# Products with V turned round: V stationary in column tiles, sums transposed, queries sharing banks

### Which function is being tuned?

```python
q = (x @ Wq.T).reshape(b, nq, H, DH)          # H = 16, DH = 64 (16 in layers 0 and 3)
k = (context @ Wk.T).reshape(b, nk, H, DH)
v = (context @ Wv.T).reshape(b, nk, H, DH)
sim = jnp.einsum('bihd,bjhd->bhij', q, k) * SCALE
attn = jax.nn.softmax(sim, axis=-1)
out = jnp.einsum('bhij,bjhd->bihd', attn, v).reshape(b, nq, H * DH)
return out @ Wo.T + bo
```

### Which lines change?

In layers 0, 2 and 3 V becomes the stationary operand and the turned probabilities the moving one (112 columns), so that the sums come out transposed, with the head's width on the partitions. In layer 2 two heads, each 64 columns of the array, are issued alternately. In layers 0 and 3 four heads, each 32 columns, are; V is stored padded with zeros, 32 columns per head, and two heads that share a column tile's rows add into the same sums. The order of heads changes to fit this, eight turned heads are kept instead of two, and the projections use three PSUM banks instead of two. VectorE copies three of eight turned heads there instead of two of eight. The transposes of the sums go; in their place one over the row sum is spread and transposed by matmuls ("i"), copied, and multiplied with the sums on VectorE. Up to four query products share one bank: in layer 2 they are then evacuated by one instruction instead of four. GpSimd clears the padding at the start and before layer 3.

```diff
-        self.lag, self.NR = (3, 3) if self.stack else (2, 3) if self.halves else (2, 2)
+        self.lag, self.NR, self.NP = (3, 3, 8) if self.stack else (2, 3, 2) if self.halves else (2, 2, 2)
+        self.together = 4 if self.stack else 2 if self.halves else 1
+        self.banks = [5, 6, 7] if self.stack else [6, 7]
+        self.GB = len(self.banks)
+        self.QG = min(4, self.NO)
...
+    def on_vector(self, g):
+
+        return int(not self.stack or g % 8 in (1, 4, 7))
+
+    def head(self, g):
+
+        i = g % self.H
+        if self.stack:
+            return i // 8 * 8 + i % 4 * 2 + i // 4 % 2
+        return i
...
                 plan += [("scores", k) for k in pair if k < G]
+                if 2 * lag <= g < G + 2 * lag:
+                    plan.append(("pv", g - 2 * lag))
...
                 plan += [("turn", k - lag) for k in pair if lag <= k < G + lag]
-                plan += [("pv", k - 2 * lag) for k in pair if 2 * lag <= k < G + 2 * lag]
...
                 if kind == "q":
-                    for c in range(ND):
-                        m = pe.matmul(dst[:, 0:S], w[0][:, c, o * P:(o + 1) * P], xnT[:, c, b * S:(b + 1) * S],
-                                      start=(c == 0), stop=(c == ND - 1))
+                    for j in range(t.QG):
+                        for c in range(ND):
+                            m = pe.matmul(dst[:, j * S:(j + 1) * S], w[0][:, c, (o + j) * P:(o + j + 1) * P],
+                                          xnT[:, c, b * S:(b + 1) * S], start=(c == 0), stop=(c == ND - 1))
...
-                        m = pe.transpose(dst[:, j * S:(j + 1) * S], on[:, (o + j) * P:(o + j + 1) * P],
-                                         ident[0:S, 0:S])
+                        pe.wait_ge(t.chain, t.ch0 + t.prep + (b + 1) * t.NC)
+                    for j in range(4):
+                        for e in range(2):
+                            h = 2 * (o + j) + e
+                            m = pe.matmul(dst[e * dh:(e + 1) * dh, j * S:(j + 1) * S],
+                                          rinv[:, b % 2, h:h + 1].broadcast_to([S, dh]), ident[0:S, 0:S],
+                                          start=(j == 0), stop=(j == 3), skip_group_check=True)
...
-                    ob, col = (4 + h // 8, h % 8 * dh) if L == 2 else (4 + b % 2, h * dh)
-                    wide = min(WIDE, t.W - h * dh) if t.stack else dh
                     for k in range(NKT):
-                        m = pe.matmul(bank[ob][0:S, col:col + wide], pTv[:, g % 2, k, :],
-                                      Vv(t, b)[:, k, h * dh:h * dh + wide],
-                                      start=(k == 0), stop=(k == NKT - 1))
-                    m.then_inc(t.pv, 1)
+                        for j in range(t.together):
+                            flags = dict(start=(k == 0), stop=(k == NKT - 1), skip_group_check=True)
+                            if t.stack:
+                                flags = dict(start=(h % 2 + k == 0), stop=(h % 2 == 1 and k == NKT - 1),
+                                             skip_group_check=True)
+                                at = b % 2 * 2 * S + h // 8 * S
+                                out, v = bank[4][j * 32:(j + 1) * 32, at:at + S], Vpad(b)[:, k, h + 2 * j, :]
+                            elif t.halves:
+                                out = bank[4 + h // 8][j * dh:(j + 1) * dh, h // 2 % 4 * S:(h // 2 % 4 + 1) * S]
+                                v = Vv(t, b)[:, k, (h + j) * dh:(h + j + 1) * dh]
+                            if H == 1:
+                                m = pe.matmul(bank[4 + b % 2][0:S, 0:D], pTv(t, g)[:, k, :], Vv(t, b)[:, k, :], **flags)
+                            else:
+                                m = pe.matmul(out, v, pTv(t, g + j)[:, k, :], **flags)
+                    m.then_inc(t.pv, t.together)
...
+                if kind == "i":
+                    freed(dve, t, n)
+                    m = min(4, t.NO)
+                    both = oT[:, o * S:(o + m) * S]
+                    sums_of = bank[4][:, b % 2 * 2 * S:(b % 2 + 1) * 2 * S] if t.stack else bank[4 + o // 4][:, 0:4 * S]
+                    ins = dve.tensor_tensor(both, sums_of, both, ALU.mult)
...
-                    if g >= 2:
-                        dve.wait_ge(t.pv, t.h0 + g - 1)
-                    dve.tensor_copy(pT[:, g % 2, :], bank[2 + g % 2][0:KT, 0:NKT * S])\
-                        .then_inc(t.pt_sbuf[g % 2], 1)
+                    if g >= t.NP:
+                        dve.wait_ge(t.pv, t.h0 + g - t.NP + 1)
+                    dve.tensor_copy(pTb(t, g), bank[2 + g % 2][0:KT, 0:NKT * S]).then_inc(t.pt_sbuf[1], 1)
...
+            pool.memset(part(V_AT, 2 * VPAD, KT), 0.0).then_inc(padded, 1)
```

More of the change, by code:

```diff
@@ L46 @@
 TOK = CHUNK * S
-WIDE = 64
 EPS = 1e-5
@@ L89 @@
 ARENA = WF_AT + 2 * SLOT1
+VPAD = NKT * 16 * 32
 TAB_AT = CTX_AT
@@ L148, in __init__ @@
         self.h0 = p.h0 + p.G if p else 0
-        self.t0 = [p.t0[k] + p.G // 2 for k in range(2)] if p else [0, 0]
-        self.b0 = [p.b0[k] + (p.NG + 1 - k) // 2 for k in range(2)] if p else [0, 0]
+        self.turns = []
+        turned = [0, 0]
+        for g in range(self.G):
+            turned[self.on_vector(g)] += 1
+            self.turns.append(turned[self.on_vector(g)])
+        self.t0 = [p.t0[k] + p.turned[k] for k in range(2)] if p else [0, 0]
+        self.turned = turned
+        self.b0 = [p.b0[k] + (len(range(k, p.NG, p.GB)) if k < p.GB else 0) for k in range(3)] if p else [0, 0, 0]
         self.g0 = p.g0 + p.NG if p else 0
@@ L156, in __init__ @@
         self.ch0 = p.ch0 + p.prep + B * p.NC if p else 0
+    def on_vector(self, g):
[5 more added lines that the diff above has]
+        return i
     def proj(self, b):
         gen = lambda kind, o, h=0: ("gen", kind, b, o, h)
-        q = [(gen("q", o), 0.45, 0) for o in range(self.NO)]
+        q = [(gen("q", o), 0.45 * self.QG, 0) for o in range(0, self.NO, self.QG)]
         k = [(gen("k", o), 1.0 if self.halves else 1.26, 0) for o in range(self.NO)]
@@ L172, in late @@
         if self.a["wo"]:
-            out += [(gen("t", o), 0.44, norm + 2) for o in range(0, self.NO, 4)]
-            out += [(gen("o"), self.NO * 0.43, norm + 3)]
+            out += [(gen("o"), self.NO * 0.43, norm + 2)]
         out += [(("stats", b), 0, norm)]
@@ L261, in steps @@
                 pair = (g, g + 1)
+                last = 2 * lag <= g < G + 2 * lag and (g + 2 - 2 * lag) % H == 0
+                if last:
+                    plan.append(("norm", (g - 2 * lag) // H))
                 plan += [("scores", k) for k in pair if k < G]
+                if 2 * lag <= g < G + 2 * lag:
+                    plan.append(("pv", g - 2 * lag))
+                if last:
+                    plan += [("gen", "i", (g - 2 * lag) // H, o, 0) for o in range(0, self.NO, 4)]
                 plan += [("turn", k - lag) for k in pair if lag <= k < G + lag]
-                plan += [("pv", k - 2 * lag) for k in pair if 2 * lag <= k < G + 2 * lag]
-                if 2 * lag <= g < G + 2 * lag and (g + 2 - 2 * lag) % H == 0:
-                    plan.append(("norm", (g - 2 * lag) // H))
                 plan += extras[g] + extras[g + 1]
@@ L269, in steps @@
         for g in range(len(extras)):
+            if self.stack:
+                first = g - lag - 4
+                if first >= 0 and first < G and (first + 4) % H == 0:
+                    plan.append(("norm", first // H))
             if g < G:
@@ L273, in steps @@
                 plan.append(("turn", g - lag))
-            if lag < g <= G + lag:
+            if self.stack:
+                if 0 <= first < G and first % 4 == 0:
+                    plan.append(("pv", first))
+                    if (first + 4) % H == 0:
+                        plan.append(("gen", "i", first // H, 0, 0))
+            elif lag < g <= G + lag:
                 plan.append(("pv", g - lag - 1))
-                if (g - lag - 1) % H == H - 1:
-                    plan.append(("norm", (g - lag - 1) // H))
+                plan.append(("norm", g - lag - 1))
             plan += extras[g]
@@ L458, in build @@
         pT = part(PT_AT, 2 * NKT * S, KT).rearrange("p (b t) -> p b t", b=2)
+        pT8 = part(V_AT + 2 * VPAD, 8 * NKT * S, KT).rearrange("p (b t) -> p b t", b=8)
         on = sb("on", [S, 1024])
@@ L521, in build @@
         att_sems = {k: sem(v) for k, v in ATT_SEMS.items() if k not in ("pt_sbuf", "ctx_landed", "gen_free")}
-        att_sems["pt_sbuf"] = [sem(f"probsT_in_sbuf{k}") for k in range(2)]
+        att_sems["pt_sbuf"] = [sem("probsT_by_scalar"), sem("probsT_by_vector")]
         att_sems["ctx_landed"] = [sem(f"ctx_landed{k}") for k in range(2)]
-        att_sems["gen_free"] = [sem(f"product_evacuated{k}") for k in range(2)]
+        att_sems["gen_free"] = [sem(f"product_evacuated{k}") for k in range(3)]
         for L in (0, 3):
@@ L545, in build @@
         b2_added = sem("b2_added")
+        padded = sem("values_padded")
```

(115 more changed lines are left out.)

14 lines of the change are left out of this document (8 added, 6 removed).

### Where does the old version spend its time?

The page is one execution under the profiler, slowest core; times in us unless marked ns, Lnnn a source line. Parts: engine busy times, 40 slices in busy tenths (PEclk is TensorE's granted clock), DMA queues, the critical chain, the costliest instruction groups (busy, mean ns, idle before and its releaser), DMA issues.

```text
span 2908.3 us, 45464 instructions
## 1 busy us (share of the span) xinstructions
PE 2584.1 (89%) x15668; PEld 2098.1 (72%) x15668; DVE 1354.4 (47%) x4098; ACT 1089.5 (37%) x2870; POOL 214.3 (7%) x245
## 2 busy tenths in 40 slices
PE   5999996999889779949999999999869689999993
PEld 4999995777656557647777777778657469999862
DVE  5667663222244532254444444444432456666504
ACT  3666661222121112214333333333212157777610
POOL 0000000111000024200000000000024200000000
PEclk8999997999989879969999999999969879999997
DMA  6776655222241112310000000000042377776300
GB/s 185 172 171 165 168 139 209 73 87 87 69 162 42 56 31 65 87 40 12 6 15 9 12 10 15 6 15 4 9 176 65 85 191 167 167 167 167 80 0 26
DMA packets 147727, 248.02 MB, mean 85 GB/s; under 512 B 14704, under 2 KB 124608, under 8 KB 144832
## 3 DMA queue, kind: packets, MB, share of 16 engines
q1 hardware_dynamic: 136560, 214.95, 27.6%
q0 software_dynamic: 10944, 30.16, 3.4%
HBM read 186.07 MB, written 58.98 MB: 84 GB/s over the span
## 4 chain that ended last, share of the span: by engine, by line
PE 86%; DVE 9%; DMA 1%; ACT 1%; issue 1%; SPq 0%; DVEq 0%; ACTq 0%; POOLq 0%; PEldq 0%
PE bank L791 15%; PE bank L774 9%; PE bank L1435 8%; PE bank L1465 5%; PE bank L705 5%; PE bank L698 5%; PE bank L694 5%; PE bank L1490 5%; PE bank L709 4%; PE bank L762 4%; PE bank L685 4%; PE bank L757 4%; PE bank L721 3%; PE bank L1478 3%; PE bank L1738 2%; PE bank L1724 2%
## 5 line engine op out<-in xcount | busy, mean ns | idle before, releaser
L791 PE MATMUL bank<-arena 125*112 125x64 f32 (+4 forms) x4704 | 555.6, 258 | 0.9 <-DVE on L988 0.6
L791 PEld LDWEIGHTS bank<-arena 125*112 125x112 f32 x4704 | 519.5, 178 | 5.1 <-issue 0.7
L774 PEld LDWEIGHTS bank<-ident,arena 112*125 112x125 f32 x2352 | 341.3, 188 | 86.6 <-issue 69.8
L774 PE MATMUL bank<-ident,arena 112*125 112x112 f32 x2352 | 369.2, 274 | 0.2 <-DVE arena L1017 0.2
L1004 DVE CUSTOM_DVE_ANT_0 arena<-bank,maskf 112x375 f32<-112x375 f32 x512 | 279.0, 545 | 157.5 <-PE bank L757 150.9
L1043 ACT ACTIVATE arena<-arena,mx 112x375 f32<-112x375 f32 x512 | 309.6, 605 | 101.0 <-DVE mx L1004 100.5
L1008 DVE TENSOR_REDUCE mx<-bank 112x1 f32<-112x375 f32 x272 | 137.3, 544 | 297.2 <-PE bank L762 290.8
L1043 ACT ACTIVATE arena<-bank,mx 112x375 f32<-112x375 f32 x272 | 153.8, 570 | 289.0 <-DVE mx L1008 288.1
L757 PE MATMUL bank<-kS,qS 128*112 128x376 f32 x512 | 236.0, 461 | 15.2 <-DMA kS<-key_halves 15.2
L1435 PE MATMUL bank<-arena 128*128 x552 | 240.4, 558 | 3.4 <-ACT arena L1537 3.2
L1017 DVE COPY arena<-bank 125x336 f32<-125x336 f32 x400 | 202.2, 506 | 73.1 <-PE bank L791 58.4
(11 more groups left out here) (207 smaller groups left out, 3423.3 us busy)
## 6 DMA issues: line engine op xcount, KB each, us to landing
kS<-key_halves SPq DMA_DIRECT2D x256, 188.0 KB, 5.5
qS<-query_halves SPq DMA_DIRECT2D x128, 224.0 KB, 4.8
arena<-in_ctxT SPq DMA_DIRECT2D x64, 376.0 KB, 4.1
key_halves<-arena SPq DMA_DIRECT2D x64, 376.0 KB, 5.0
arena<-in_f_out SPq DMA_DIRECT2D x22, 768.0 KB, 4.4
query_halves<-arena SPq DMA_DIRECT2D x32, 448.0 KB, 2.8
arena<-in_f_up SPq DMA_DIRECT2D x4, 2816.0 KB, 19.5
arena<-results SPq DMA_DIRECT2D x20, 448.0 KB, 8.4
```

Of the source, the lines that this page charges most:

```text
L774: m = pe.transpose(bank[2 + g % 2][0:KT, k * S:(k + 1) * S], pr[:, g % t.NR, k * KT:(k + 1) * KT], ident[0:S, 0:S])
L791: m = pe.matmul(bank[ob][0:S, col:col + wide], pTv[:, g % 2, k, :], Vv(t, b)[:, k, h * dh:h * dh + wide], start=(k == 0), stop=(k == NKT - 1))
```

### What were the times without the change?

| | |
|---|---|
| time, median of 3 runs | 2907.07 us (2906.94 to 2907.54) |
| the profiled execution, its time and its span | 2910.14 us, 2908.3 us |
| mean granted clock | 0.938 |
| busy: PE, PEld, DVE, ACT, POOL | 2584.1, 2098.1, 1354.4, 1089.5, 214.3 us |
| chain of waits, share of the span | PE 86%, DVE 9%, DMA 1%, ACT 1% |
| product with V (L791), PE | 4704 instructions, 555.6 us busy, 258 ns each |
| its weight loads (L791), PEld | 519.5 us busy, 178 ns each |
| transposes of probabilities (L774), PE | 2352 instructions, 369.2 us busy |
| copies of those to SBUF | VectorE (L1017) 400, 506 ns each; ScalarE (L1050) 384, 450 ns each |
| exponentials of layers 0 and 3 (L1043), ACT | 512, 605 ns each |
| maxima of layers 0 and 3 (L1004), DVE | 512, 545 ns each |

### What was expected?

TensorE was taken to bound layer 2, and DMA, at 20.4 us a batch, to hold up layers 0 and 3; 118 us there plus 65 to 85 us in layer 2 gave 183 to 205 us: 2715 us, between 2630 and 2810.

### Faster or slower?

Change in run time: -6.6%.

The changed kernel takes 2713.99 us (median of 4 runs, 2708.27 to 2718.66), against 2907.01 us before (4 runs). The ratio is 0.9337, 95% interval 0.9316 to 0.9357: 193 us less. The span of the profiled execution is 2706.5 us against 2908.3 us.

What follows compares the result with a forecast made beforehand.

Steps and rivals of the forecast that it cites:

- TensorE sets the pace: In the three changed attentions TensorE is busy 97% of layer 2 and all of layer 3; other engines have room.
- column tiles overlap: Products with V: neighbouring column tiles overlap, taken as two abreast; if not, about 3020 us; slower was given 0.06.
- The product of four heads: Layers 0 and 3: 24 instructions of about 0.116 us, two abreast, take 12 steps, 1.4 us, against 2.2 us before.
- the best case: Layers 0 and 3: with column tiles overlapping four abreast, the product of four heads takes 0.7 us.
- Layers 0 and 3 were to fall: A batch falls from 24.7 to 21 us, with DMA at 20.4 us; 3.7 us times 32 batches, 118 us.
- the product of a pair of heads: Layer 2: a pair falls from 1.08 us to six steps, 0.7 us; 0.4 us times 128, 49 us.
- Spreading the reciprocals: Layer 2: it takes twice the instructions of the old transposes and costs about 8 us.
- The queries of a batch: Layer 2: queries evacuated together may give back most of TensorE's 3% idle time, 24 us over the stage.
- Layer 1 was to keep its time: Layer 1, like the feed-forwards, was claimed to keep its time.
- 118 + 85: Upper end of the sum: 118 us from layers 0 and 3, perhaps 85 us in layer 2 if narrow weights load faster.
- 118 + 65: Lower end of the sum, 183 us: 118 us from layers 0 and 3, some 65 us from layer 2.

### Why was the prediction right, and where it was not?

The main cause of the measured 193 us is that the products with V of different heads are issued alternately, each head in its own column tile of the array, so that neighbouring instructions overlap. With the same instructions issued head by head, so that neighbours share a tile, the kernel took 2821.4 us instead of 2714.0 us: the alternation alone is worth 107 us. Neighbours that share a tile also add into the same sums, and no run parts the two. The second cause is the queries that share a bank: with one bank and one evacuation each again in layers 1 and 2 the kernel took 2766.1 us, 52 us more. What remains, some 34 us if the two simply add, was not isolated; 18 us of it lie in layers 0 and 3. What the turning round with narrower weights, the third bank and the eight buffers each bring was not run.

Point by point:

- That TensorE sets the pace, and that the other engines have room, held for the kernel before and for layer 2: TensorE was 97 to 100% busy there, and the layers got shorter as its work did. In layers 0 and 3 of the changed kernel it is busy for 90% and waits for the others, as told below.
- That column tiles overlap, as the row tiles of layer 2's scores do, held, and it was the step on which everything hung: the 24 instructions of four heads take 0.71 us when neighbours differ in tile and 1.33 us when they mostly don't. The Trainium skill says the same (TensorE: Matmul & The Clock Gate, Part 3, "The mechanism"): each tile of the array can hold other weights, and products in different tiles overlap. That page also has products start and end strictly in order of issue. That a change of the order alone moved the time from 0.71 to 1.33 us fits this; no run here shows where single instructions end.
- The product of four heads was put at 1.4 us, from an overlap of two abreast and 0.116 us for an instruction, at best at 0.7 us. It took 0.71 to 0.78 us. The overlap was about right, 1.33 / 0.71 = 1.9; the mis-sized part is the unit. It came from products with 128 columns of weights; with 32 columns one instruction takes 0.055 us with its neighbours mostly in the same tile. The time for the group thus lay at the best case, for another reason than the one given.
- Layers 0 and 3 were to fall from 24.7 to 21 us per batch, 118 us in all, held up by DMA at 20.4 us. From the first to the last query product a batch fell from 24.8 to 22.1 us in layer 0 and from 24.1 to 21.3 us in layer 3, and the two layers gave 94 us. This is the step that failed: DMA wasn't the limit. With three quarters of the reload of stacked queries and keys left out, DMA's share fell from 0.80 to 0.36 and the time stayed (2717.2 us). What held TensorE was a new wait, which the prediction didn't have. The product of four heads reads the copy of the fourth head's turned probabilities, and only the next head's scores and transposes stand between; before, the product of the head in front stood there too. In 250 us of layer 3 TensorE waited 18.8 us for these copies, where the kernel before showed no wait. With the product issued one head later those waits went and the kernel took 2689.9 us, 24 us less. What holds the 20.7 us that a batch of layer 3 then takes stays open: it is not DMA, as with the product later and three quarters of the reload left out the kernel took 2686.2 us; TensorE is busy for 97%, and small gaps ahead of scores are seen.
- In layer 2 the product of a pair of heads was to save 0.4 us, 49 us in all. It fell from 1.11 to 0.73 us, 0.38 us, 49 us. Spreading the reciprocals by matmuls was to cost 8 us; it holds TensorE for 1.64 us a batch where the old transposes of the sums held it for 1.27 us, which makes 6 us.
- The queries of a batch, four products to a bank and evacuated together, were to give back most of 24 us of idle time in layer 2. In the changed kernel with one bank and one evacuation each again the layer took 42 us more. This term was mis-sized: it was read from the idle time of one stretch in the middle of the layer. Idle time shows only a part: the start of the queries to the start of what follows fell from 5.72 to 3.67 us a batch, 33 us over the layer, while 1.42 us of each 5.72 us was shown as idle. And the first batch of the layer, outside that stretch, had a wait of 11.1 us for one evacuation, where the changed kernel has one of 7.4 us.
- Layer 1 was to keep its time. It became 13 us shorter, 10 of them by the shared queries, which the prediction hadn't looked at there.
- The range of the sum was added up wrongly: 118 + 85 is 203 us, not 205.

So 118 + 65 = 183 us to 203 us forecast meet 94 + 87 + 13 us in the attentions and 8 us between them, 202 us between the two profiled spans. The medians lie 193 us apart: the profiled execution of the changed kernel (2708.3 us) was the fastest of its four. The time of 2715 us, 192 us below the kernel before, was met to 1 us partly by luck: the gain in layers 0 and 3 was put 24 us too high, and the gains in layers 2 and 1 22 and 13 us too low.

### What carries over to other kernels?

When an operand is narrower than the array, try it as the stationary one and issue the products of several heads alternately, one column tile each: the order decides, not only the tiles (107 of 193 us here). Joining several small steps into one puts all their inputs ahead of it: leave one more unit of other work between the last input's copy and the joined step. To see what an evacuation costs, measure from the start of the products to the start of what follows them; idle time shows only a part (1.42 of 2.05 us here).

### What did the runs show of the hardware?

- With neighbours mostly in the same tile, the time of one instruction of an fp32 product with 112 moving columns went with the columns of its weights: 0.055 us with 32 (24 in 1.33 us), 0.080 us with 64 (12 in 0.96 us), 0.115 us with 128 (32 in 3.67 us). Alternating over four tiles brought the first to 0.030 us, over two tiles the second to 0.061 us. So alternating gave 1.9 times with four tiles and 1.3 times with two, not 4 and 2; the shortest step was not looked for.
- A DMA share of 0.80 with 190 GB/s in layers 0 and 3 cost nothing here: with three quarters of the reload left out, at 0.36 and 106 GB/s, the two layers took 376.0 and 362.7 us against 375.6 and 361.9 us.
- TensorE's idle time of 10% in layers 0 and 3, in pieces of at most 0.7 us, left the granted clock at 1.00, the upper level.
